# Local attention: scores of 64 by 32 tiles one head after the other, probabilities turned by VectorE

## What was changed

The scores of a unit become 32 products of 64 rows by 32 columns with 64 moving columns, each head in a bank of its own: for each of four tiles of tokens, four products of one head (one per window), then four of the other. The mask is written by two products. `k_t` loses its zeros and ScalarE copies it in one piece. The probabilities are turned in blocks of 32 by 32 by VectorE, straight into `probs_t`. Because these blocks stay on their partitions, the values are products of 32 rows, two (the previous keys and the own keys) added in PSUM, and x is turned once per unit into `rows_of` in place of two to four windows. The banks 2 to 5 are shared between q, k, the scores and the values of different units. GpSimd adds the halves of the squares, so that VectorE's sum reads half as many. The order of calls on TensorE, ScalarE and VectorE changes.

```diff
-    TURN_LAG, SCORE_LAG, WEIGH_LAG, COPY_LAG, VALUE_LAG, OUT_LAG = 4, 5, 6, 7, 10, 11
-    KEYS_LAG, ADD_LAG, NORM_LAG, SCALE_LAG = 3, 1, 2, 3
+    TURN_LAG, SCORE_LAG, WEIGH_LAG, VALUE_LAG, OUT_LAG = 4, 5, 6, 10, 11
+    KEYS_LAG, ADD_LAG, NORM_LAG, SCALE_LAG = 5, 1, 2, 3
...
-        RAW_A, RAW_B, TURN, SCORE, Z_A, Z_B, OUT, FFN = range(8)
+        RAW_A, RAW_B, OUT, FFN = 0, 1, 6, 7
+        SHARED = 2
+        Q_BANK, K_BANK, SCORE = SHARED, SHARED + 1, SHARED + 2
...
+            def take_shared(s):
+                if s - TURN_LAG < 0 or s - VALUE_LAG >= TOTAL:
+                    return
+                if s - TURN_LAG < TOTAL:
+                    pe.wait_ge(k_ready, s - TURN_LAG + 1)
...
+            def turn_rows(u):
...
+                t, own = u.pair // 2, u.pair % 2
+                first = PAD + t * P - (0 if own else W)
+                pe.transpose(psum[:, SHARED, N // 2:N // 2 + P], xs[:, u.n % 2, first:first + P], ident[:]) \
+                    .then_inc(rows_turned, 1)
...
             def scores(u):
...
                 pe.wait_ge(k_ready, u.g + 1)
-                need(pe, p_ready, u.g - 1)
-                pe.matmul(psum[:, SCORE, :], identb[:], mask[:], start=True, stop=True)
+                need(pe, z_ready, u.g + SCORE_LAG - VALUE_LAG)
...
+                for h in range(2):
+                    pe.matmul(psum[:, SCORE + h, :NT * GK], identb[:], mask[:], start=True, stop=True)
                 for t in range(NT):
+                    for h in range(2):
+                        for w in range(4):
+                            q0, rows = t * P + w * W, slice(DH * h, DH * h + DH)
+                            last = pe.matmul(psum[W * w:W * w + W, SCORE + h, t * GK:(t + 1) * GK],
+                                             q_t[rows, u.two, q0:q0 + W], k_t[rows, u.two, q0:q0 + GK],
+                                             start=False, stop=True, skip_group_check=True)
+                last.then_inc(scored, 1)
+
+            def values(u, s):
...
+                pe.wait_ge(p_turned, GROUP * (u.group + 1))
+                if s - SCORE_LAG < TOTAL:
+                    pe.wait_ge(centred, s - SCORE_LAG + 1)
+                for own in range(2):
                     for w in range(4):
-                        q0 = t * P + w * W
-                        last = pe.matmul(psum[W * w:W * w + W, SCORE, t * P:(t + 1) * P],
-                                         q_t[:, u.two, q0:q0 + W], k_t[:, u.two, :, q0:q0 + GK],
-                                         start=False, stop=True, skip_group_check=True)
-                last.then_inc(scored, 1)
...
+                        rows = slice(W * w, W * w + W)
+                        last = pe.matmul(psum[:, SHARED + w, 0:N // 2], rows_of[rows, u.n % 2, u.member, own, :],
+                                         probs_t[rows, u.group % 2, 2 * u.member + own].rearrange("p a h q -> p (a h q)"),
+                                         start=own == 0, stop=own == 1)
                 last.then_inc(zed, 1)
...
                 turn(unit_at(s, TURN_LAG), 0)
+                turn(unit_at(s, TURN_LAG), 1)
                 scores(unit_at(s, SCORE_LAG))
-                values(unit_at(s, VALUE_LAG))
-                turn(unit_at(s, TURN_LAG), 1)
+                project_out(unit_at(s, OUT_LAG))
                 ffn_first(s)
-                project_out(unit_at(s, OUT_LAG))
-                turn_windows(unit_at(s, KEYS_LAG))
-                turn_probs(unit_at(s, WEIGH_LAG))
+                take_shared(s)
+                turn_rows(unit_at(s, KEYS_LAG))
+                values(unit_at(s, VALUE_LAG), s)
                 ffn_second(s)
...
+            def turn_probs(u):
...
+                dve.wait_ge(weighed, u.g + 1)
...
+                dve.transpose(probs_t[:, u.group % 2, :, u.member].rearrange("p b h q -> p h b q"),
+                              probs[:, u.four, :].rearrange("p (h b q) -> p h b q", h=2, q=W)).then_inc(p_turned, 1)
...
+            def halve_squares(u):
...
+                x = sq[:, u.two, :].rearrange("p (a s d) -> p a s d", s=2, d=DH // 2)
+                pool.tensor_tensor(x[:, :, 0, :], x[:, :, 0, :], x[:, :, 1, :], ALU.add).then_inc(halved, 1)
```

More of the change, by code:

```diff
@@ L527, in layers @@
     GROUP = 4
-    PAD = GK + W
+    PAD = W
     M_BATCH = 4
@@ L549, in layers @@
         scales = sb("scales", [P, 2, DH])
-        mask = sb("mask", [P, N], BF16)
+        mask = sb("mask", [P, NT * GK], BF16)
         identb = sb("identb", [P, P], BF16)
@@ L561, in layers @@
         q_t = sb("q_t", [P, 2, N])
-        k_t = sb("k_t", [P, 2, 2, W + N])
+        k_t = sb("k_t", [P, 2, W + N])
         top = sb("score_max", [P, 2, 8])
@@ L566, in layers @@
         probs = sb("probs", [P, 4, N])
-        probs_t = sb("probs_t", [P, 2, NW, GROUP, W])
-        windows = sb("windows", [P, 2, NW + 2, C])
-        z_t = sb("z_t", [P, 2, 2, GROUP, P])
+        probs_t = sb("probs_t", [P, 2, NT * 2, GROUP, 2, W])
+        rows_of = sb("rows_of", [P, 2, NT, 2, C])
+        z_t = sb("z_t", [P, 2, GROUP * 2, P])
         xf = sb("xf", [P, N])
@@ L591, in layers @@
         q_turned, k_turned, q_ready, k_ready = sem("q_turned"), sem("k_turned"), sem("q_ready"), sem("k_ready")
-        windows_turned, windows_ready = sem("windows_turned"), sem("windows_ready")
+        rows_turned, rows_ready = sem("x_rows_turned"), sem("x_rows_ready")
         scored, maxed, centred, exped = sem("scored"), sem("maxed"), sem("centred"), sem("exped")
         added_up, inverted, weighed = sem("added_up"), sem("inverted"), sem("weighed")
-        p_turned, p_ready = sem("p_turned"), sem("p_ready")
+        halved, p_turned = sem("halved"), sem("p_turned")
         zed, z_ready, y_done, att_added = sem("zed"), sem("z_ready"), sem("y_done"), sem("att_added")
@@ L599, in layers @@
         f_squared, var_ready, var_copied = sem("f_squared"), sem("var_ready"), sem("var_copied")
-        rstd_step, rows_ready, rows_turned = sem("rstd_step"), sem("rows_ready"), sem("rows_turned")
+        rstd_step, rstd_spread, rstd_turned = sem("rstd_step"), sem("rstd_spread"), sem("rstd_turned")
         f_scaled, ln_done = sem("f_scaled"), sem("ln_done")
@@ L650, in _ @@
         def _(sp):
-            for dst, src in ((base[:], rotary), (sq[:, 0, :N], window_mask)):
+            for dst, src in ((base[:], rotary), (sq[:, 0, :NT * GK], window_mask)):
                 sp.dma_start(dst, src).then_inc(consts_loaded, 16)
@@ L716, in turn @@
                     pe.wait_ge(scaled, u.g + 1)
-                    pe.wait_ge(windows_ready, u.g + 1)
-                else:
-                    pe.wait_ge(q_ready, u.g + 1)
+                    need(pe, z_ready, u.g + TURN_LAG - VALUE_LAG)
+                    need(pe, rows_ready, u.g + TURN_LAG - KEYS_LAG)
+                    if u.g < VALUE_LAG:
+                        need(pe, k_ready, u.g)
                 src = rot_a[:, u.a_buf].rearrange("p (t a d) -> p t a d", t=NT, a=2)
                 for t in range(NT):
-                    last = pe.transpose(psum[:, TURN, t * P:(t + 1) * P], src[:, t, j, :], ident[:])
+                    last = pe.transpose(psum[:, (Q_BANK, K_BANK)[j], t * P:(t + 1) * P], src[:, t, j, :], ident[:])
                 last.then_inc((q_turned, k_turned)[j], 1)
-            def turn_windows(u):
+            def take_shared(s):
[3 more added lines that the diff above has]
+                    pe.wait_ge(k_ready, s - TURN_LAG + 1)
+                else:
+                    pe.wait_ge(z_ready, s - VALUE_LAG)
+                    pe.wait_ge(rows_ready, min(s - KEYS_LAG, TOTAL))
+            def turn_rows(u):
                 if u is None:
                     return
[L729 to L734, removed]
+                t, own = u.pair // 2, u.pair % 2
+                first = PAD + t * P - (0 if own else W)
+                pe.transpose(psum[:, SHARED, N // 2:N // 2 + P], xs[:, u.n % 2, first:first + P], ident[:]) \
+                    .then_inc(rows_turned, 1)
             def scores(u):
@@ new lines, in scores @@
+                if u.g < VALUE_LAG:
+                    need(pe, centred, u.g)
+                for h in range(2):
+                    pe.matmul(psum[:, SCORE + h, :NT * GK], identb[:], mask[:], start=True, stop=True)
+                for t in range(NT):
+                    for h in range(2):
[4 more added lines that the diff above has]
+                                             start=False, stop=True, skip_group_check=True)
@@ L749, in scores @@
                 last.then_inc(scored, 1)
-            def turn_probs(u):
+            def values(u, s):
                 if u is None:
                     return
[L755 to L776, removed]
+                pe.wait_ge(p_turned, GROUP * (u.group + 1))
@@ L791, in project_out @@
                         last = pe.matmul(psum[:, OUT, u.member * P:(u.member + 1) * P],
-                                         m_of[:, u.layer % 2, h, GROUP * second + i, :], z_t[:, u.two, h, i, :],
```

(97 more changed lines are left out.)

6 lines of the change are left out of this document (removed).

## The program it belongs to

```python
# B, N, C = 8, 512, 128; 16 heads of 64; windows of 32 queries
for i in range(6):
    t = shift_tokens(x)                      # half of the channels one token later
    q, k, v = split(t @ Wqkv[i])
    q, k = l2norm(q) * q_scale[i], l2norm(k) * k_scale[i]
    q, k = rotary(q) , rotary(k)             # with a scale per position
    # each window of 32 queries sees its own 32 keys and the 32 before
    sim = einsum('bhwie,bhwje->bhwij', q, look_back(k)) * 8
    attn = softmax(where(mask, -max, sim))
    x = einsum('bhwij,bhwje->bhwie', attn, look_back(v)) @ Wo[i] + x
    x = ffn_layer(shift_tokens(x)) + x       # layernorm, gated gelu, 341 wide
```

## Where the time went without the edit

| | |
|---|---|
| median of 3 runs | 4276.3 us |
| the profiled execution's own time | 4266.41 us |
| its span | 4264.5 us |
| TensorE matmul busy | 3918.1 us (92%) |
| TensorE weight load busy (overlaps the matmuls) | 3133.1 us (73%) |
| VectorE busy | 3127.1 us (73%) |
| ScalarE busy | 2713.3 us (64%) |
| GpSimd busy | 2074.0 us (49%) |
| mean granted TensorE clock | 0.967 |

### Its profile

One profiled execution on the slowest core, in us unless ns is written; L12 is line 12 of the kernel. 1 busy time (PEld: TensorE's weight loads), 2 busy tenths in 40 slices (PEclk: granted clock), 3 DMA queues, 4 the chain that ended last, 5 costly groups with the idle time before them and its releaser, 6 DMA issues. The chain is left out here.

```text
span 4264.5 us, 102196 instructions
## 1 busy us (share of the span) xinstructions
PE 3918.1 (92%) x39488; PEld 3133.1 (73%) x39488; DVE 3127.1 (73%) x7181; ACT 2713.3 (64%) x4894; POOL 2074.0 (49%) x1217
## 2 busy tenths in 40 slices
PE   3777778999999999999999999999999999999997
PEld 2555556877877877777777777778787787777774
DVE  5655538887778777777787778777877777778772
ACT  0343445767677676767777676767767676767763
POOL 1000006656565565556565555655555655656550
PEclk7787889999999999999999999999999999999998
DMA  3222210000000000000000000000000000000000
GB/s 110 73 69 69 69 35 11 2 2 2 7 7 2 16 2 2 12 2 16 2 1 7 7 2 16 2 2 12 2 17 1 2 6 7 2 7 2 2 2 20
DMA packets 70639, 66.61 MB, mean 16 GB/s; under 512 B 5374, under 2 KB 65020, under 8 KB 70140
## 3 DMA queue, kind: packets, MB, share of 16 engines
q1 hardware_dynamic: 70156, 60.00, 5.1%
HBM read 38.76 MB, written 21.23 MB: 14 GB/s over the span
## 5 line engine op out<-in xcount | busy, mean ns | idle before, releaser
L1264 POOL TENSOR_TENSOR rot_a<-rot_a,rot_b 128x1024 f32<-128x1024 f32 x384 | 908.0, 2365 | 314.8 <-DVE rot_b L1085 311.3
L1281 POOL TENSOR_TENSOR probs<-probs,rden 128x512 f32<-128x512 f32 x384 | 400.4, 1043 | 1187.5 <-DVE rden L1153 1187.5
L706 PE MATMUL psum<-wqk,xs 128*128 128x256 f32 x3072 | 748.1, 387 | 83.3 <-ACT xs L920 42.2
L791 PEld LDWEIGHTS psum<-z_t,m_of 128*128 128x128 f32 x6144 | 734.4, 192 | 115.9 <-issue 114.4
L973 ACT COPY z_t<-psum 128x512 f32<-128x512 f32 x768 | 412.3, 589 | 625.5 <-PE psum L773 625.5
L1085 DVE TENSOR_TENSOR rot_a<-psum,rotary_table 128x512 f32<-128x512 f32 x768 | 526.6, 686 | 347.7 <-ACT sq L936 341.0
L791 PE MATMUL psum<-z_t,m_of 128*128 128x128 f32 x6144 | 749.6, 275 | 0.0
L706 PEld LDWEIGHTS psum<-wqk,xs 128*128 128x128 f32 x3072 | 568.6, 192 | 234.0 <-issue 115.6
L1273 POOL TENSOR_TENSOR rot_a<-rot_a,rnorm 128x1024 f32<-128x1024 f32 x384 | 730.7, 1903 | 0.0
L936 ACT ACTIVATE sq<-psum 128x512 f32<-128x512 f32 x768 | 448.0, 599 | 280.5 <-PE psum L706 280.4
L722 PE MATMUL psum<-ident,rot_a 128*128 128x128 f32 x3072 | 484.8, 280 | 49.7 <-ACT windows L958 49.0
(11 more groups left out here) (131 smaller groups left out, 6028.3 us busy)
## 6 DMA issues: line engine op xcount, KB each, us to landing
att_scratch<-att_parts SPq DMA_DIRECT2D x48, 384.0 KB, 3.3
att_stacked<-att_scratch SPq DMA_DIRECT2D x32, 576.0 KB
wqk<-w_qkv SPq DMA_DIRECT2D x24, 256.0 KB, 3.3
wvt<-w_vt SPq DMA_DIRECT2D x6, 512.0 KB, 4.4
wo<-w_o SPq DMA_DIRECT2D x6, 512.0 KB, 5.6
out<-x_rows SPq DMA_DIRECT2D x8, 256.0 KB, 3.5
w<-w SPq DMA_DIRECT2D x6, 341.0 KB
w<-w SPq DMA_DIRECT2D x12, 64.0 KB
```

What stands on the lines that cost most here:

```text
L706: last = pe.matmul(psum[:, RAW_A + half, i * 2 * P:(i + 1) * 2 * P], xs[:, u.n % 2, PAD + t * P:PAD + (t + 1) * P], wqk[:, u.pair].rearran ...
L791: last = pe.matmul(psum[:, OUT, u.member * P:(u.member + 1) * P], m_of[:, u.layer % 2, h, GROUP * second + i, :], z_t[:, u.two, h, i, :], ...
L1264: pool.tensor_tensor(a, a, b[:, :, ::-1, :], ALU.add).then_inc(rotated, 1)
L1281: pool.tensor_tensor(p, p, rden[:, u.two, :].unsqueeze(2).broadcast_to([P, 8, GK]), ALU.mult) \
```

## Expected

The prediction took TensorE to bound the 384 layer steps: each gains 0.65 us and loses 0.8 us on the scores, and 384 times 0.15 is 58 us more. It predicted 4325 us, between 4160 and 4430.

## Timing with the edit

Slower: a run takes 5.4% more time than it did.

The kernel after takes 4506.7 us (median of 4 runs, 4499.77 to 4508.93) against 4272.3 us before (median of 4 runs; the 4276.3 us above is the median of three of them): a ratio of 1.0541, 95% interval 1.0521 to 1.0562. The direction was forecast; the size, 234 us, is outside the range, and the reason given for it turns out to be wrong.

A forecast was written before the change was run, and what follows sets the result against it.

The forecast's parts named there:

- TensorE loses the turned probabilities, windows and a gap: TensorE, each step: four probability transposes gone (0.44 us), one window transpose (about 0.15), q and k together (some 0.05): 0.65 us less.
- the scores would take 1.8 us: TensorE, each step: 64 half-width records with 64 loads, hardly overlapping, take 1.8 us against 1.01, 0.8 us more.
- the wait of the values for the centring: TensorE's values wait behind VectorE's products, maxima and subtraction; said to fit in 7.5 us a step and counted as nothing.
- 7.5 us of VectorE's work a step: VectorE's time per step, in which the new wait of the values was said to fit.
- the turns on TensorE wait less on window copies: TensorE's transposes were to wait less on window copies; counted as nothing.
- VectorE's load stays even: VectorE, each step: turning 128x512 adds about 0.7 us, while its sum of squares halves from 1.21 us.
- Slower: Whole kernel: the direction forecast, chance 0.55, against 0.38 for faster and 0.07 for the same.
- The term that made the forecast slower: TensorE, each step: gains 0.65 us, loses 0.8 us on the scores; 384 times 0.15 is 58 us.

## Looking back

### Why the prediction was wrong

The kernel went from 4272 to 4507 us, and the main cause is one small VectorE instruction. The change moved the clamp of 32 sums of squares (a `tensor_scalar` from SBUF to SBUF) behind the first products of the step, where GpSimd is scaling q and k. There it is held until GpSimd's instruction ends: 1.11 us on average instead of 0.19, in every second of 384 steps, and 192 times 0.91 us is 176 us. With the same clamp written as a reduction at the same place it took 0.21 us and the kernel 4328.8 us, 178 us less. Moved in the same way in the old kernel, with nothing else changed, it took 0.90 us on average and cost 108 us. The Trainium skill, page "SBUF — State Buffer", section "Who interferes with whom", says that such an operation can take the port pair which VectorE shares with GpSimd, and that whichever comes second waits for the whole of the other's instruction, while a reduction does not contend. By that rule, the trace agrees: 186 clamps of the kernel after end 34 to 43 ns after an instruction of GpSimd, and the reduction never waits.

Point by point:

- **That TensorE loses the turned probabilities, windows and a gap, 0.65 us a step: nearly right.** A step without feed-forward work has 6.96 us of TensorE's parts instead of 7.70, of which 0.22 us come from the scores and some 0.5 from what was removed.
- **That the scores would take 1.8 us, 0.8 more, because loads or issue set their pace and loads on shared rows hardly overlap: wrong, and it carried the forecast.** They take 0.79 us, 0.22 less than the 1.01 before. A record of 64 columns with its load took 12 ns, where one of 128 columns took 32. Eight records of 256 columns on the whole array take 1.73 us (2528.05 to 2529.78 us before), so 64 columns are an estimated 54 ns: tiles of 64 rows by 32 columns ran some 4.4 at a time, and neither loads nor issue held them at 32 ns a pair. Alternating the heads instead of grouping them changed neither the 0.79 us nor the time (4501.3 us).
- **That the wait of the values for the centring counts as nothing: wrong, and this is where the time went.** It was to fit into 7.5 us of VectorE's work a step, a figure that the one row given for VectorE does not yield and that is near the average (780 us busy in 108 steps, 7.2 us). But the inverse root of the norms, 11 small operations one behind the other, runs in the even steps only, and TensorE cannot borrow from the odd ones: the values share banks with the scores and wait for the centring, and the next projection waits for the end of the inverse root, whose numbers lie in its bank. In a step without feed-forward work that has the inverse root, TensorE is idle for 2.05 and 0.52 us after the change, and without the held clamp still for 1.04 and 0.83. Over the layers its idle time for VectorE rose from 30 to 334 us.
- **That the turns on TensorE wait less on window copies, counted as nothing: wrong in sign.** TensorE's wait for ScalarE's copy of the windows was 46 us over the layers, that for its copy of the rows is 67 us after, and the wait for the copies of x rose from 42 to 91 us.
- **That VectorE's load stays even, since a turn of 0.7 us comes and half a sum of squares goes: right as to its work (0.70 us for the turn, 1.21 to 0.65 for the sum), and it misled.** With the clamp free VectorE is busy for 3133 us against 3127 before; with the held clamp for 3300. What counted was where VectorE's operations stand, relative to what TensorE and GpSimd do.
- **Slower: right by luck.** The term that made the forecast slower (0.15 us a step on TensorE, 58 us in all; added to 4276 this gives 4334 us, and 4325 was written) has the wrong sign. TensorE's work fell, by 0.46 us in a step with feed-forward work and no wait to 0.74 us in one without: some 180 to 280 us in 384 steps, an estimate.

The rest of the loss, 50 us above the old kernel even with the clamp free, and the gain that did not come, is mainly VectorE's chain in the even steps. With the clamp free and 6 small operations of the inverse root left out the kernel took 4178.6 us, 150 us less, with TensorE's instructions untouched; the same omission in the old kernel gave 48 us. So about 100 us are the change's own. They hide a gain of 52 us: with the short inverse root in both, the changed kernel with the free clamp takes 4178.6 us and the old one 4230.7. What stays in every version of the changed kernel is ScalarE's part: TensorE is idle for 154 to 161 us for its copies, where the old kernel has 97. The trace shows that wait; what its removal would give was not measured.

Open is what the granted clock costs. In 2000 to 3000 us its mean fell from 1.00 to 0.98; short stretches at 1.2 GHz, 199 us in all from the first projection to the last against 24 before, follow idle time of TensorE. Most of them (38 of 51) begin at the end of the seventh step of eight and run into the next projection, one of which took 3.75 us instead of 1.9. The 175 us more at 1.2 GHz can have cost at most half of that, 87 us, an estimate. Spare products in the idle time ahead freed that projection, but stretches at 1.2 GHz came at other places, 139 us in all, and the time stayed (4503.0 us).

### What to carry to other kernels

When an instruction is moved on VectorE, look at what GpSimd runs at the new place: a tiny SBUF-to-SBUF `tensor_scalar` can cost as much as a whole GpSimd instruction, and a form that does not wait (here a reduction over pairs) is the cheap cure. When a change ties TensorE to another engine's result within a step, add up that engine's chain for the heaviest step, not for the average one; a buffer or bank that is shared takes away the slack that evened them out. A lower busy share of the limiting engine after a change that should have helped is the sign to look for its new wait. And compare busy times per step or over the whole run: in a stretch of fixed length a slower kernel does fewer steps, and an engine that lost time can look as busy as before.

### What the runs showed of the hardware that was not expected

- The hold lasts to the end of GpSimd's instruction plus 34 to 43 ns in all 186 held clamps, though VectorE's own work is small (32 elements a partition, 0.17 us when free). In the old kernel, with the clamp moved beside GpSimd's scaling, it took up to 1.91 us, the length of the whole scaling (1.90 us).
- 64 f32 records of 64 rows by 32 columns with 64 moving columns take 0.79 us with their 64 loads, 12 ns each, in either order of the heads.
- 16 spare products in one idle stretch brought the projection behind it from 3.75 to 1.97 us, but stretches at 1.2 GHz then appeared at other steps.
